# Three rotations ahead of the moments, a recurrence spread over the slots, and a norm by row block

## The edit

At the head of batches 1 to 3, VectorE does the rotations of both heads first, with the moments of the last batch's output between the third and the fourth; the recurrence's exponents, which stood ahead of all rotations, come behind them. ScalarE's exponentials, GpSimd's products, VectorE's sums, inverse, output norm and the sum with the bias go into later slots. The strikes of the search are dealt out anew: group 0 has one fewer, group 3 one more. In the last batch the second norm, moments, root and scaling, is done for one row block after the other.

```diff
@@ rounds
-    return ((0, (1, 1, 0, 1), (0, 0, 0, 1), 0), (3, (1, 1, 0, 1), (0, 0, 0, 3), 0), (3, (1, 1, 0, 1), (0, 0, 0, 3), 0),
-            (3, (1, 1, 0, 1), (0, 0, 0, 4), 0))[g]
+    return ((0, (1, 0, 0, 0), (0, 0, 0, 2), 0), (3, (1, 1, 0, 1), (0, 0, 0, 3), 0), (3, (1, 1, 0, 1), (0, 0, 0, 3), 0),
+            (3, (1, 1, 0, 1), (0, 0, 1, 4), 0))[g]
@@ GpSimd
+            def tile_roots(i):
+                for t in range(TC):
+                    pool.wait_ge(s_vart, TC * i + t + 1)
+                    tt(rstd[:, 0, t:t + 1], var[:, 0, t:t + 1], mhalf[:, 0, t:t + 1], ALU.pow).then_inc(s_rstdt, 1)
...
                     sines(4 * G, 1)
-                    root(("out", b - 1))
                     sines(4 * G + 1, 0)
                     sines(4 * G + 1, 1)
-                if more:
+                    root(("out", b - 1))
+                elif more:
                     ev_products(4 * b + 4 + g)
...
-                    if more and hh == 1:
+                    if more and g == hh == 0:
+                        ev_products(4 * b + 4)
+                    if more and hh == (1 if g > 0 else 2):
                         sum_products(4 * b + 4 + g)
...
-                root(("h", b))
+                if more:
+                    root(("h", b))
+                else:
+                    tile_roots(0)
@@ ScalarE
                         swapped(G, g, hh, 0)
-                        if more and hh == 0:
-                            exponentials(4 * b + 4)
                         swapped(G, g, hh, 1)
...
                     if hh == 0:
                         values_out(3)
+                        if more and g == 0:
+                            exponentials(4 * b + 4)
@@ VectorE
+            def tile_moments(t):
+                v.drain()
+                v.bn_stats(st[:, t, :], h[:, t, :])
+                v.drain()
+                v.bn_aggr(mv[:, t, :], st[:, t, :])
+                v.drain()
+                v.tensor_scalar(var[:, 0, t:t + 1], mv[:, t, 1:2], EPS, None, ALU.add).then_inc(s_vart, 1)
+
+            def tile_normed(i, t, dst, done):
+                dve.wait_ge(s_rstdt, TC * i + t + 1)
+                v.tensor_scalar(dst[:, t, :], h[:, t, :], mv[:, t, 0:1], rstd[:, 0, t:t + 1], ALU.subtract,
+                                ALU.mult).then_inc(done, 1)
...
+                if g == 0:
+                    rotate(G, g, 0, 0)
+                    rotate(G, g, 0, 1)
+                    rotate(G, g, 1, 0)
+                    moments(h)
+                    rotate(G, g, 1, 1)
                 if more:
                     exponents(4 * k + g)
-                if g == 0:
-                    for hh in range(2):
-                        rotate(G, g, hh, 0)
-                        rotate(G, g, hh, 1)
-                        if hh == 0:
-                            moments(h)
-                    normed_to(("out", b - 1), h, fo).then_inc(s_fin, 1)
                 search(k, START)
...
+                    if g == hh == 0:
+                        normed_to(("out", b - 1), h, fo).then_inc(s_fin, 1)
                     if f"slot{hh}" in at:
                         decide(k)
-                    if more and hh == 0:
+                    if more and hh == (0 if g > 0 else 1):
                         sums(4 * k + g)
-                    if more and hh == 2:
+                    if g == 0 and hh == 2:
+                        with_bias()
+                    if more and hh == (2 if g > 0 else 3):
                         inverse(4 * k + g)
+                    if hh < 3:
+                        search(k, AFTER[hh])
                     if more and hh == 3 and g > 0:
                         gated(4 * k + g)
-                if g == 0:
-                    with_bias()
...
+                if not more and g == NG - 1:
+                    for t in range(TC):
+                        tile_moments(t)
+                        if t > 0:
+                            tile_normed(0, t - 1, xn, s_xn)
+                    tile_normed(0, TC - 1, xn, s_xn)
@@ after the groups, VectorE
-                layer_norm(("h", b), h, xn, s_xn)
                 if more:
+                    layer_norm(("h", b), h, xn, s_xn)
```

More of the change, by code:

```diff
@@ L683, in _ @@
                         weight_lo(21 + 2 * e)
-            for t in range(TC):
-                pool.wait_ge(s_vart, t + 1)
-                tt(rstd[:, 0, t:t + 1], var[:, 0, t:t + 1], mhalf[:, 0, t:t + 1], ALU.pow).then_inc(s_rstdt, 1)
+            tile_roots(1)
         @block.scalar
@@ L1453, in last_expert @@
                 def last_expert():
[L1455 to L1458, removed]
                     for t in range(TC):
                         add_expert(E - 1, (t,))
[L1461 to L1466, removed]
+                        tile_moments(t)
                         if t > 0:
-                            norm(t - 1)
-                    norm(TC - 1)
+                            tile_normed(1, t - 1, fo, s_fint)
+                    tile_normed(1, TC - 1, fo, s_fint)
                 if more:
```

## What the kernel has to compute

```
x = LN(x + (sigmoid(rec @ Wr) * wkv(key @ Wk, value @ Wv)) @ Wo)    # wkv: recurrence along the tokens
x = LN(x + xattn(ctx, x))      # similarity, its 153 largest of each row kept
a = h + attention(LN(h))       # 16 heads of 128, rotary q and k, causal softmax
h = a + moe(LN(a))             # 4 experts, the best two of each token
x = LN(x + h)
# the attention:
q = q * cos + rotate_half(q) * sin          # k likewise
probs = softmax(causal(q @ k.T / sqrt(128)))
out = probs @ v
```

## Where the time went without the edit

| | |
|---|---|
| median of 3 runs | 1892.65 us |
| the profiled execution | 1892.42 us, span 1890.6 us, mean granted clock 0.979 |
| PE (matmul) busy | 1770.7 us, 94% |
| DVE busy | 1332.6 us, 70% |
| ACT busy | 975.7 us, 52% |
| POOL busy | 675.4 us, 36% |

### Its profile

One profiled execution on the slowest core, in us unless ns is written; L12 is line 12 of the kernel. 1 busy time (PEld: TensorE's weight loads), 2 busy tenths in 40 slices (PEclk: granted clock), 3 DMA queues, 4 the chain that ended last, 5 costly groups with the idle time before them and its releaser, 6 DMA issues.

```text
span 1890.6 us, 22229 instructions
## 1 busy us (share of the span) xinstructions
PE 1770.7 (94%) x7392; PEld 1285.6 (68%) x7392; DVE 1332.6 (70%) x2654; ACT 975.7 (52%) x1958; POOL 675.4 (36%) x468
## 2 busy tenths in 40 slices
PE   8997998998989999999999989999999999999798
PEld 3433465766656677777767877777767877777576
DVE  6998887878787657888886478888865364453522
ACT  5656365656754454566654456556552353463222
POOL 3677433535453514243222224324312222221122
PEclk9998999999999899999999999999999999999899
DMA  7757534254374663515254542551543634242341
GB/s 293 286 203 278 221 134 171 97 195 153 104 294 153 253 234 112 167 51 173 107 223 156 202 144 89 179 166 51 195 155 136 213 122 156 77 125 102 121 152 49
DMA packets 110706, 306.71 MB, mean 162 GB/s; under 512 B 5488, under 2 KB 79600, under 8 KB 95232
## 3 DMA queue, kind: packets, MB, share of 16 engines
q1 hardware_dynamic: 108000, 286.36, 42.8%
q10 hardware_dynamic: 2592, 18.93, 2.7%
HBM read 230.82 MB, written 74.45 MB: 161 GB/s over the span
## 4 chain that ended last, share of the span: by engine, by line
PE 56%; DVE 19%; DVEq 7%; ACT 7%; POOL 5%; issue 3%; DMA 1%; ACTq 1%; POOLq 0%; SPq 0%
PE ps L1562 12%; PE ps L1564 11%; PE ps L1563 11%; PE ps L1636 6%; PE ps L1675 5%; PE ps L1543 3%; DVEq L111 2%; PE ps L1554 2%; POOL sh L571 2%; DVE PrPT L1094 2%; DVE qk L1070 2%; DVE m L108 2%; DVE wkv L1184 2%; PE ps L1744 1%; DVE nmax L1086 1%
## 5 line engine op out<-in xcount | busy, mean ns | idle before, releaser
L571 POOL TENSOR_TENSOR sh<-sh,rope 128x512 f32<-128x512 f32 x128 | 176.3, 1378 | 452.7 <-ACT sh L815 346.1
L1562 PE MATMUL ps<-xh,w 128*128 128x512 f32 x768 | 311.4, 406 | 5.0 <-ACT rc L978 2.7
L1564 PE MATMUL ps<-xh,w 128*128 128x512 f32 x768 | 300.8, 392 | 0.0
L1563 PE MATMUL ps<-xl,w 128*128 128x512 f32 x768 | 300.2, 391 | 0.0
L824 ACT ACTIVATE PrPT<-ps,nmax 128x128 f32<-128x128 f32 (+3 forms) x256 | 132.1, 525 | 119.5 <-DVE nmax L1086 119.1
L1562 PE MATMUL ps<-w,oh 128*128 128x512 f32 x448 | 184.2, 411 | 5.9 <-POOL ol L592 3.7
L776 ACT ACTIVATE signs<-tk,cand,sgn 128x512 bf16<-128x512 f32 x186 | 150.1, 809 | 63.1 <-DVE cand L1125 47.6
L1636 PE MATMUL ps<-qk 128*128 128x128 f32 (+3 forms) x512 | 171.1, 454 | 7.8 <-DVE qk L1070 7.8
L1564 PE MATMUL ps<-w,ol 128*128 128x512 f32 x448 | 176.7, 394 | 0.0
L1563 PE MATMUL ps<-w,oh 128*128 128x512 f32 x448 | 176.5, 394 | 0.0
L1562 PEld LDWEIGHTS ps<-xh,w 128*128 128x128 f32 x768 | 144.7, 188 | 38.9 <-ACT rc L978 4.8
(11 more groups left out here) (200 smaller groups left out, 3603.6 us busy)
## 6 DMA issues: line engine op xcount, KB each, us to landing
w<-w_scratch SPq DMA_DIRECT2D x60, 2048.0 KB, 8.2
w_scratch<-w SPq DMA_DIRECT2D x18, 2048.0 KB, 10.6
w<-w_scratch SPq DMA_DIRECT2D x72, 512.0 KB, 6.9
ws<-in_wset SPq DMA_DIRECT2D x36, 512.0 KB, 6.1
kvr_scratch<-h SPq DMA_DIRECT2D x48, 256.0 KB, 6.0
w_scratch<-w ACTq DMA_DIRECT2D x6, 2048.0 KB, 12.1
wkv<-kvr_scratch SPq DMA_DIRECT2D x16, 768.0 KB, 5.1
qk<-in_wset ACTq DMA_DIRECT2D x10, 512.0 KB, 6.2
```

The source lines that it names most:

```text
L571: tt(sh[:, a, :], sh[:, a, :], rope[:, 1, :], ALU.mult).then_inc(s_rs, 1)
L1562: mm(dst, ah, bh, start=start, stop=False, skip_group_check=True)
L1563: mm(dst, ah, bl, start=False, stop=False, skip_group_check=True)
L1564: ins = mm(dst, al, bh, start=False, stop=stop, skip_group_check=True)
```

## Timing with the edit

Change in run time: +0.35%.

| | before | after |
|---|---|---|
| median | 1892.74 us (1888.5 to 1897.15, 20 runs) | 1901.41 us (1891.8 to 1906.99, 20 runs) |
| ratio to before | | 1.0035 (1.0024 to 1.0047) |
| span of the profiled execution | 1890.6 us | 1900.6 us |
| mean granted clock | 0.979 | 0.973 |

The change makes the kernel slower by 0.35%, 6.6 us of 1892.7. The forecast was 1882.0 us, faster. The two medians as they stand differ by 8.7 us, the two profiled executions by 10.0; the text goes by the ratio and its interval.

What follows compares the result with a forecast made beforehand. TensorE, busy 94% of the span, was taken to bound the kernel where the change acts. Sum: 1892.65 - 10.6 (head waits) + 1 (full slots) - 1 (clock) = 1882.0 us, range 1879.3 to 1887.0.

Steps and rivals of the forecast that it cites:

- The head: Heads of batches 1 and 2: three rotations ahead of the moments remove both pairs of TensorE waits, 2 x 5.3 = 10.6 us.
- The slots: Group 0's four slots: about 6.7 us of VectorE work comes in, a 1.4 us strike goes out; 1 us lost.
- The clock: Right behind the head's stall: the granted clock's dip to 0.86 may shrink, winning about 1 us in all.
- The last batch's norm: Last batch, second norm by row block: the transposes' earlier start is eaten by the longer chain, 0 us.
- The rival: First groups' slots turn late, about 5 us more than won in each of three heads: 1898 us; chance of slower 0.02.

## Review

### Why the prediction was wrong

The main cause: at the head of batches 1 and 2 the change removes 5.3 us of TensorE's waits for rotations, as forecast, and puts VectorE's freed pieces into attention slots (the stretch of one head each) that had no room: TensorE already waited there for VectorE, 0.23, 0.73 and 0.94 us in batch 2. With the pieces in them, and GpSimd's products running beside, the probabilities and the group's last sum come late by 3.46, 2.73 and 2.66 us. A strike of the search (one step of it, 1.4 us) moved to group 3 adds about 2 us of waits there in each batch. Over both batches the waits grow by about 7 us more than the heads win, the size of the loss; in the profiled execution the granted clock also fell to half for a while behind each of the three waits, where before it did so once. Ratio to before: 1.0035 (1.0024 to 1.0047), 6.6 us slower, against a forecast of 10.6 us faster.

**The head: right.** The forecast was that three rotations ahead of the moments remove both waits, 2 x 5.3 us. No wait for a rotation is left in either head. TensorE there gains 8.7 us in batch 1 and 7.5 in batch 2, the waits and the dip of the clock that had followed them.

**The slots: this step failed.** The prediction added VectorE's busy time over the whole group (about 6.7 us of exponents and output norm come in, a strike of 1.4 us goes out, and four windows had 1 to 3 us free each) and let 1 us be lost. The waits in group 0 of batch 2, outside the head, grew by 6.95 us instead. The list of moved work was wrong too: the output norm had run in the first of those windows already (2.87 us at 1119.43 in the kernel before), and the sum with the bias, which moves into a slot, is not in the list. Three pieces cost what the sum did not hold:

- The output norm in slot 0. It takes 2.86 us there and makes the transposes of the next probabilities wait 3.46 us. Put back into the head, alone, it takes the kernel to a ratio of 1.0000 (0.9981 to 1.0018), and that wait is 0.42 us. In the head it cost TensorE at most 0.7 us: VectorE has room there once the exponents stand last. It is not that VectorE has more work of its own in slot 0 than before: the norm stands where two scans and a strike of the search, 3.9 us, had stood. By the traces the lateness has two further sources. Beside GpSimd's products the norm takes 2.86 us instead of 1.92, the scaling of the probabilities 2.65 instead of 0.82 and the rotation's last sum 1.74 instead of 0.69, 3.8 us more in all. And ScalarE's exponential of 1.92 us, which now stands ahead of the slot's swap of halves, lets that rotation come 1.3 us later against TensorE's work. Neither was taken away alone.
- The sum with the bias in slot 2. Alone it is 2.5 us of work; beside four GpSimd products, three of the recurrence and one of a rotation, it takes 6.82. With the recurrence's four products left out, and nothing of VectorE's changed, it takes 2.49 us, the wait of 2.73 us is gone and the ratio is 0.9973 (0.9963 to 0.9983). Moved one slot ahead, where GpSimd is idle, it takes 2.47 us and the kernel is faster than before, 0.9964 (0.9945 to 0.9983). Each of the four sums, two SBUF inputs, takes about 1.7 us instead of 0.62 beside products of 1.5 to 1.7 us, while in the kernel before three of the maxima, read from PSUM, take 1.31 us both beside such a product (at 1147.07) and with GpSimd idle (at 1123.34). The Trainium skill, SBUF — State Buffer, section "SBUF: two separate sides", says that VectorE and GpSimd lock a shared pair of ports for a whole instruction, and that VectorE's instructions with two SBUF inputs are among those that take part. The trace agrees that such instructions hold each other up; that it is a lock, no run here shows by itself.
- The strike moved to group 3. The forecast counted it only as 1.4 us less in group 0. It makes the waits of group 3 grow from 1.3 to 3.3 us in batch 2 and from 1.4 to 3.1 in batch 1. Left out, alone, it takes the ratio from 1.0035 to 1.0004 (0.9987 to 1.0022).

**The clock: this term had the wrong sign.** About 1 us was expected back. The head's dip did go, but in the profiled execution each of the three new waits had its own, in batch 1 as in batch 2: in batch 2 the mean over 12 us is 0.86 three times, 1.7 us each, against once before. The dips do not follow from the length alone: with the bias sum in slot 1, waits of 3.48 and 2.11 us in batch 2 passed at a granted clock of 1.00, and with the norm in the head the same wait of 2.75 us had a dip in batch 2 and none in batch 1. How much the clock costs in most runs is open: the profiled execution has the lowest mean granted clock of the changed kernel's 20 runs, 0.973 against 0.974 to 0.982 in the others.

**The last batch's norm: right.** The forecast was 0: an earlier start eaten by a longer chain. From the start of the last sum to the end of the sixteen transposes it is 11.08 us against 11.14. To the first product of the experts it is 18.03 against 17.56 us, as more of the gate products between run at half clock (0.63 us each instead of 0.39).

**The rival.** The forecast named, for the other side, slots that turn late by more than the head wins, at 1898 us, with a chance of 0.02 for a slower kernel. The slots did turn late, and the time by the ratio is 1899.3 us (1892.65 x 1.0035); 0.02 was far too small. That the two times are near is luck: its price, 5 us more than is won in each of three heads, gives 1892.65 + 15 = 1907.7 us and not 1898, and it put lateness in all three heads; batch 3, in which the recurrence does not run, stayed within 0.4 us.

What stays open: the shares of the single causes don't add up (undone one by one they give 5.9 us for the strike, 6.6 for the norm and 6.8 or 13.4 for the sum with the bias, by where it goes; all three together give 13.6), because a slot cured early passes part of its lateness on and because dips of the clock come and go between kernels. With all three placements mended the kernel is 7.0 us faster than before, not the 10.6 us of the head. What is left then is, in each of batches 1 and 2, a wait of 3.2 us behind slot 1, which holds the scans and the sum with the bias, and behind it a dip of the clock that costs 3.4 us more. Whether VectorE's pieces can be placed so that no slot is late was not tried.

### What to carry to other kernels

Work taken off a stall must be priced in the slot where it lands, not over the stage. Look there for two things: whether TensorE already waits for the engine that gets the work (here it did, 0.23 to 0.94 us, so that nothing was free although VectorE was idle for 1 to 3 us of each window of 11 to 12), and what the other engines run in the same microseconds. A VectorE instruction with both inputs in SBUF took more than two and a half times as long beside GpSimd's here, so two engines that each have time to spare can still make each other late. A wait traded for three shorter ones can cost more than its own length, since each may be followed by a stretch of half clock.

### What was not expected of the hardware

- Four VectorE sums of 128x512 f32 took 6.82 us beside four GpSimd products and 2.47 to 2.49 us without them; with one tensor input, the output norm took 2.86 us beside GpSimd and 1.92 us with it idle, and two scalings of 128x384 took 2.65 and 0.82 us.
- Waits of TensorE of 2.66 and 2.73 us, amid otherwise dense matmuls, were each followed by a dip of the granted clock to 0.86 over 12 us; waits of 3.48 and 2.11 us in another kernel were not. A wait of 2.75 us was followed by a dip to 0.72 in one batch and by none in the other, in the same execution.
- The same kernel's runs spread more than the effect of one slot: 1891.8 to 1906.99 us over 20 runs after the change, 1888.5 to 1897.15 before.
